# The low half of the next chunk's condition: formed by VectorE behind the group maxima instead of by GpSimd

**Trace summary.** The page is one execution under the profiler, slowest core; times in us unless marked ns, Lnnn a source line. Parts: engine busy times, 40 slices in busy tenths (PEclk is TensorE's granted clock), DMA queues, the critical chain, the costliest instruction groups (busy, mean ns, idle before and its releaser), DMA issues.

```text
span 921.8 us, 15162 instructions
## 1 busy us (share of the span) xinstructions
PE 879.9 (95%) x3748; PEld 689.3 (75%) x3748; DVE 686.7 (75%) x1026; ACT 577.6 (63%) x940; POOL 354.6 (38%) x325
## 2 busy tenths in 40 slices
PE   4989889979999999999999999999999999999996
PEld 3766667657777877777777777777777777777874
DVE  6689987657777777777777777777677777777775
ACT  3566656566666666666666666666666666666663
POOL 4576666343333333333333333332433233322221
PEclk9899999999999999999999999999999999999999
DMA  6300001332333223322332233223322332222224
GB/s 211 117 24 23 23 23 36 122 110 72 76 109 100 78 71 113 96 75 77 113 94 73 70 114 95 70 70 114 95 70 70 114 95 70 70 75 70 72 88 161
DMA packets 39791, 78.77 MB, mean 85 GB/s; under 512 B 4640, under 2 KB 6048, under 8 KB 39776
## 3 DMA queue, kind: packets, MB, share of 16 engines
q1 hardware_dynamic: 39200, 78.43, 28.7%
q10 hardware_dynamic: 576, 0.17, 0.1%
HBM read 70.06 MB, written 8.52 MB: 85 GB/s over the span
## 4 chain that ended last, share of the span: by engine, by line
PE 80%; issue 5%; ACT 4%; POOL 4%; DVE 4%; DMA 1%; SPq 1%; DVEq 0%; POOLq 0%; ACTq 0%
PE ps L326 79%; POOL arena_r L1070 1%; POOL arena_r L1075 1%; ACT arena_r L547 1%; ACT L608 1%; POOL arena_f L1021 1%; ACT arena_f L582 1%; DVE arena_f L756 1%; DVE arena_f L807 1%; DMA packed_scratch<-arena_r 1%; DMA y<-in_xT 1%; ACT arena_f L608 0%; DVE arena_f L896 0%; ACT arena_f L547 0%; POOL arena_r L1025 0%
## 5 line engine op out<-in xcount | busy, mean ns | idle before, releaser
L547 ACT ACTIVATE arena_r<-arena_f 64x512 fp32r<-64x512 f32 (+4 forms) x490 | 302.7, 632 | 24.1 <-DVE arena_f L807 6.7
L326 PE MATMUL ps<-h_split,arena_r 128*128 (+3 forms) x1056 | 275.4, 400 | 2.8 <-DVE h_split L800 2.4
L326 PE MATMUL ps<-arena_r 128*128 128x512 f32 (+3 forms) x880 | 232.0, 402 | 10.6 <-DVE arena_r L783 5.0
L326 PEld LDWEIGHTS ps<-h_split,arena_r 128*128 128x128 f32 (+1 forms) x1056 | 196.9, 188 | 55.3 <-issue 4.4
L326 PEld LDWEIGHTS ps<-arena_r 128*128 128x128 f32 (+3 forms) x880 | 164.9, 190 | 53.4 <-issue 8.5
L326 PE MATMUL ps<-h_split,W_even 128*128 (+3 forms) x768 | 200.6, 396 | 0.5 <-ACT arena_f L547 0.3
L326 PEld LDWEIGHTS ps<-h_split,W_even 128*128 128x128 f32 (+1 forms) x768 | 141.6, 185 | 39.1 <-issue 2.2
L326 PE MATMUL ps<-arena_r,W_even 128*128 128x512 f32 (+4 forms) x640 | 164.6, 394 | 1.3 <-DVE arena_r L937 1.3
L1114 POOL TENSOR_TENSOR arena_f<-arena_f 128x512 f32<-128x512 f32 x64 | 82.8, 1293 | 187.8 <-ACT arena_f L691 187.8
L326 PEld LDWEIGHTS ps<-arena_r,W_even 128*128 128x128 f32 (+4 forms) x640 | 118.5, 185 | 31.1 <-issue 1.7
L547 ACT ACTIVATE arena_f<-ps 64x512 f32<-64x512 f32 (+2 forms) x96 | 55.1, 574 | 133.7 <-PE ps L326 117.8
(11 more groups left out here) (99 smaller groups left out, 900.2 us busy)
## 6 DMA issues: line engine op xcount, KB each, us to landing
arena_f<-soft_scratch SPq DMA_DIRECT2D x128, 256.0 KB, 3.5
arena_r<-packed_scratch SPq DMA_DIRECT2D x192, 48.0 KB
arena_f<-soft_scratch SPq DMA_DIRECT2D x64, 128.0 KB
raw<-in_raw SPq DMA_DIRECT2D x8, 996.0 KB, 5.0
y<-in_xT SPq DMA_DIRECT2D x8, 512.0 KB, 4.0
out_T<-y SPq DMA_DIRECT2D x8, 512.0 KB, 3.8
packed_scratch<-arena_r SPq DMA_DIRECT2D x24, 128.0 KB
scales<-in_scale SPq DMA_DIRECT2D x8, 368.0 KB, 4.0
```

Source lines behind the costliest of these rows:

```text
L326: mm = pe.matmul(out, lhsT, rhs, start=first and n == 0, stop=last and n == len(parts) - 1)
L547: return act.activation(out, in_, ACT.Copy)
```

**Starting point.**

- median of 3 runs: 921.71 us (921.41 to 922.33)
- profiled execution: 923.62 us, span 921.8 us
- TensorE matmuls (PE): 879.9 us busy, 95% of the span
- TensorE weight loads (PEld): 689.3 us, 75%
- VectorE (DVE): 686.7 us, 75%
- ScalarE (ACT): 577.6 us, 63%
- GpSimd (POOL): 354.6 us, 38%
- the moved subtraction on GpSimd (L1025): 7 times, 2.42 us median, from 27.7 to 145.3 us

**Computes.**

```python
def reference(x, cond_1024, ...):              # x: 128 x 32 x 256, float32
    # condition: for each of the 128 rows, over its 32 positions
    q_emb = relu(q @ W3 + b3)
    xc    = (n * v + v.sum(1)) * q_emb         # n = 32
    h     = relu(xc @ W2 + b2)                 # 4096 tokens x 256
    # router, 64 experts, top 6
    scores = softmax(h @ gate_weight.T); topk_w, topk_idx = top_k(scores, 6)
    flat   = w_dense[:, inv_mapping]           # 8 groups of 8
    scalar = flat.sum(-1)
    soft   = softmax(where(flat == 0, -1e9, flat), -1)
    # 8 groups of low-rank adapters on gate, up and down; shared expert
    y  = einsum('fth,tf->th', expert(h, soft), scalar)
    sh = silu(h @ sh_gate.T) * (h @ sh_up.T) @ sh_down.T
    return x + y + sh
```

**Patch.** The subtraction that forms the low half of the condition of chunk c+1 leaves GpSimd's list, where it stood behind `condition_q` and ahead of the low half of the shared expert's first block. It enters VectorE's list, behind `groups_less_max` of chunk c-1 and ahead of the four `max` operations of the router of chunk c. The operation, its operands and the semaphore that it raises are the same.

```diff
@@ VectorE, phase1
                 dve.wait_ge(lg_ok, c + 1)
                 if not first:
                     groups_less_max(c - 1)
+                if not last:
+                    dve.wait_ge(xc_hi, c + 2)
+                    dve.tensor_tensor(xcs[:, 1], xc, f32(xcs[:, 0]), sub).then_inc(xc_lo, 1)
                 for j in range(TT):
                     mx = dve.max(top[:, j, :], lg[:, j, :])
                 mx.then_inc(top_ok, 1)
@@ GpSimd
-            def condition_low(c):
-                pool.wait_ge(xc_hi, c + 1)
-                pool.tensor_tensor(xcs[:, 1], xc, f32(xcs[:, 0]), sub).then_inc(xc_lo, 1)
-
@@ GpSimd, phase1
                 else:
                     condition_q(c + 1)
-                    condition_low(c + 1)
                 shared_low(c, 0)
```

**Forecast.** The prediction took the first phase to be bound by a loop of 19.6 us turns through TensorE, ScalarE and VectorE. A loss of 0.75 us in six turns, 4.5 us, gave 926.0 us, range 918.8 to 929.5.

**Effect.** New time over old: 1.0023, so close to no change.

The kernel after the change takes 924.16 us, the median of 20 runs (922.40 to 927.83); the kernel before, timed with it in 20 runs, takes 922.17 us (920.82 to 926.26). The ratio is 1.0023 with a 95% interval of 1.0013 to 1.0033: slower by 2.1 us, between 1.2 and 3.0. The profiled execution is one of the slowest, 927.52 us with a span of 925.7 us.

A forecast was written before the change was run, and what follows sets the result against it.

The forecast's parts named there:

- The turn-taking: VectorE and GpSimd, first phase: operations with two SBUF operands alternate; GpSimd enters at 85.85 for about 1.16 us.
- The strongest way to the other side: VectorE keeps its turn from L828 to the moved operation: 0.3 to 0.5 us saved a turn, 919.5 us; faster 0.27.
- the sign: Whole kernel: slower by over 0.2% at 0.60, within 0.2% at 0.13, faster by over 0.2% at 0.27.
- that step of the sum: First phase: 0.75 us lost a turn, six turns giving 4.5 us, the first turn about nothing: 926 us.
- the late product: TensorE: the condition's product starts just after the low half ends, and that end was forecast 0.75 us later.
- the later low half: Moved subtraction on VectorE: ends near 88.2, 0.75 us later than GpSimd ended it before.
- the later maxima: Router's maxima on VectorE: start 0.5 us later than the 87.71 of before.
- the collision with GpSimd's weight split: GpSimd's weight split meets the next VectorE subtraction; no size of its own, included in 0.75 us a turn.
- the start of the third shared block on TensorE: TensorE: this block starts only after VectorE's product, weight loads idle 0.52 us before; a longer VectorE list lengthens the turn.

**Why the prediction was right, and where it was too large.**

**The main cause.** The kernel became slower by 2.1 us (interval 1.2 to 3.0) because the moved subtraction on VectorE has to wait for an operation of GpSimd that the change itself set free: the low half of a block of the shared expert. Undelayed it takes 1.22 us; in five of its seven places it takes 2.33. One added wait, by which GpSimd starts its operation only behind the subtraction, brought the subtraction to 1.22 us, a turn of the first phase (one pass of its loop over chunks) from 20.27 to 19.21 us (19.6 before the change), and the kernel to 920.56 us, against 922.08 for the kernel before (ratio 0.9982, interval 0.9963 to 1.0001). So the longer list of VectorE is not what costs: with the same list and the other order the turn is shorter than before. Nor is it the clock: the turns of 20.27 and of 19.6 us both run at a granted clock of 1.00.

**The turn-taking was forecast, and held.** The prediction read from the trace of the kernel before that VectorE and GpSimd take turns on operations with two SBUF operands, that the one which waits gets in between two instructions of the other, and that ScalarE releases GpSimd's low half of the block while VectorE's small subtraction L828 is at work. In the trace after, L828 starts at 85.79, GpSimd's block at 85.84, and the moved subtraction starts at 86.13 but ends only at 88.46. The Trainium skill (SBUF — State Buffer, "SBUF: two separate sides" and "Who interferes with whom") states that a VectorE instruction with two SBUF inputs and a GpSimd instruction that reads SBUF exclude each other for a whole instruction; the trace agrees, with 2.33 us against 1.22. VectorE's four `max` operations, which have one input, are not held: they take 0.59 us in all, though GpSimd's cast is still under way when they begin. The page says that the first to start gets the ports; for an engine that comes while the other has a row of such instructions, the runs show that it gets in after the one under way.

**The strongest way to the other side did not come about as a rule.** It was that VectorE keeps its turn from L828 to the moved subtraction, which follows without a gap. There is no gap, and GpSimd still got in, in five turns of six: its block started 0.24 to 0.33 us ahead of the moved subtraction there. Only in the second turn, where it started 0.48 us after the subtraction, did VectorE go first (and in the first turn, where it started 0.08 us after). So the sign hung on about 0.3 us in the order of two starts, which the prediction had put at 0.4 from the trace before (a release at 85.45 inside an operation that would end near 85.85).

**The size was too large.** The prediction took 0.75 us for each of six turns, 4.5 us, and 926.0 us; that step of the sum was mis-sized, in the number of turns that lose. Measured are 0.68 us in five turns, 3.4 us, and the second turn of the phase, which the prediction counted among the six, saves 0.64: from VectorE's copy of the router's logits to the end of its group normalisation it takes 11.28 us instead of 11.92, at full clock in both. The turns together give about 2.7 us, inside the measured interval. The prediction took all six turns for alike, from one that it had looked at; the second differs because the one-time scaling of weights on GpSimd shifts the releases.

**Of the 0.68 us all but a little comes through VectorE's chain, not through the late product.** The prediction counted 0.75 us for the later low half and 0.5 for the later maxima (the router's `max` operations), and took the collision with GpSimd's weight split, its cast and subtraction for the expert weights, as the rest of the turn's loss. In the trace the low half ends 0.67 us later and the maxima start 0.38 us later, both counted from the transposes on TensorE ahead of the router. The VectorE subtraction after them takes 1.01 us instead of 0.76, held longer by the weight split: 0.25 us. That is 0.63 of the 0.68. With the weight split put elsewhere that subtraction took 0.43 us and the turn 19.71 us, though the moved subtraction was still held to 2.33 us and TensorE's product of the condition started as late as after the change. This kernel took 921.56 us, no longer than the kernel before, but not because the hold of the moved subtraction is free: the move takes away 0.58 us a turn, of which 0.34 us (0.76 against 0.42 unheld) were lost before the change already. The product, which was delayed by 0.67 us, does not set the turn; TensorE has slack later, where it waits for VectorE's normalised groups (1.57 us, and 1.35 with the weight split elsewhere). Nor does the start of the third shared block on TensorE, by which the prediction had VectorE's list reach the turn: with the weight split elsewhere it came 0.42 us later than before the change, and the turn was 0.11 us longer. The chain that sets it runs through VectorE's router operations and its group normalisation.

**What stays open.** Over the second to the seventh turn, with 1.57 us taken off each turn at a mean granted clock of 0.92, the differences to the kernel before sum to +2.7 us after the change, −2.3 with GpSimd made to wait, +2.3 with the moved subtraction ahead of the group maxima, and −0.1 with the weight split elsewhere. The times differ by +2.1 (1.2 to 3.0), −1.7 (−3.4 to 0.1), +3.8 (2.4 to 5.1) and −1.4 (−2.7 to −0.1). So each sum lies in the interval or at its edge, with up to 1.5 us between sum and median. The first turn, which mixes the two clock levels in every trace, and what follows the seventh are not in the sums. Turns at 0.92 come in varying number and place, and the mean granted clock of the timed runs differs: 0.9929, 0.9913, 0.9900 and 0.9923 in the same order, 0.9911 for the kernel before. The two higher means go with times below the sum and the two lower with times above it, but what sets the number of such turns was not tried.

**What to carry to other kernels.**

Before an elementwise operation with two SBUF operands is moved from GpSimd to VectorE, look up what GpSimd will do in the time that it gains: if that also works on SBUF and starts before the moved operation does, as here in five turns of seven, it slips in and VectorE pays for both. An order that hangs on 0.3 us between the two engines can be set by a wait on the engine that has time, here GpSimd, and this was worth about 1.1 us in each of those turns. And a delayed input of the busiest engine is no proof of a loss: compare, in several kernels, which start keeps a constant distance to the end of the turn.

**What the runs showed of the hardware beyond what was expected.**

VectorE gave up its turn between two instructions that follow each other without a gap: L828 ran from 85.79 to 86.22, the next was already started at 86.13, and GpSimd's operation, started at 85.84, was done first. GpSimd does the same: it lost its turn to the moved subtraction between its block's low half and its weight cast, which started at 87.33 and took 1.45 us instead of 0.46, the median of the same cast in this trace. In all seven places of the moved subtraction the operation that had started first was done first. An operation's length in the timeline thus includes its waiting for the other engine, and a row that looks like a slow instruction is read together with what the other engine had under way at its start.
